# Keys and values of a four-layer transformer made in other stages, projections without GpSimd, sum tables laid out by partition

### What does this kernel compute?

```python
x = x + L0_xattn(_layernorm(x), ctx_1024, ctx_1024, ...)
x = x + L0_ffn(_layernorm(x), ...)     # 8 experts and a shared one, gated
x = x + L1_xattn(_layernorm(x), ctx_1024, ctx_1024, ...)
x = x + L1_ffn(_layernorm(x), ...)     # 8 experts, the best one, gelu
x = x + L2_xattn(_layernorm(x), ctx_1024, ctx_1024, mask, ...)
x = x + L2_ffn(_layernorm(x), ...)     # routing given as an input
x = x + L3_xattn(_layernorm(x), ctx_1024, ctx_1024, ...)   # rotary q and k
x = x + L3_ffn(_layernorm(x), ...)     # 64 experts, the best 8, 64 slots each

def xattn(q_in, k_in, v_in):           # 16 heads of 8 features
    q, k, v = q_in @ Wq.T + bq, k_in @ Wk.T + bk, v_in @ Wv.T + bv
    if layer == 3:
        q, k = q * cos + rotate_half(q) * sin, k * cos + rotate_half(k) * sin
    p = softmax(q k^T * scale + mask)  # per head and per sequence of 128
    return (p v) @ Wo.T + bo
```

### What was edited?

- Keys and values are made by `context_tensor`, `context_scalar` and, for layer 3, `context_vector`. Of the eight groups, six (EARLY) of layer 0 are made in `setup`, and six of layers 1 and 2 in `route` of layers 0 and 1. The other two are made at the head of `project` for layers 0 and 1, and in `places` for layer 2. All eight of layer 3 are made at the head of `routed_gelu`, its keys written over the context. ScalarE evicts them. The values' bias goes into the output bias by a small matmul.
- `project` keeps the queries. VectorE does the spreading over heads (one group instead of two, the second now in `attend`); in layer 3 ScalarE normalises and VectorE does the rotation with its addition.
- `setup` loads the first weights, then the context in four parts, then x; masks are converted at the end of layer 0's `project`. Means and variances are combined by `moments` in place of 32 aggregate instructions.
- The sum tables hold token t = 128 j + p in row 33 p + j, so `finish` reads 4 KB in a piece; `dispatch` computes that row.

```diff
...
+EARLY = NG - 2
 SUMS = 4
+SUM_PITCH = NT + 1
+NEAREST = float(3 * 2 ** 22)
...
+class Context:
+    def __init__(self, nc, c, layer, own, banks, first=0):
+        self.layer, self.rope, self.first = layer, layer == 3, first
+        self.k_psum, self.v_psum, self.k_kept, self.v_kept, self.k_ready = semaphores(
+            nc, c, f"c{layer}{first}", "kp vp kkept vkept k")
+        self.k_bank, self.other_bank, self.v_bank = banks
+        self.wk, self.wv = c.wa[:, layer, 1, :], c.wa[:, layer, 2, :]
+        if self.rope:
+            self.rot, = scratch(nc, own, f"c{layer}", dict(rot=([P, 2, GN], F32)))
+def context_tensor(nc, c, s, pe, g):
+    src = c.ctxT[:, (s.first + g) * GN:(s.first + g + 1) * GN]
+    k_bank, v_bank = s.k_bank[g % len(s.k_bank)], s.v_bank[g % len(s.v_bank)]
+    if g >= len(s.k_bank):
+        pe.wait_ge(s.k_kept, g + 1 - len(s.k_bank))
+    last = nc.tensor.matmul(k_bank, s.wk, src, start=True, stop=True)
+    if s.rope:
+        last = nc.tensor.matmul(s.other_bank[g % len(s.other_bank)], c.wrot[:, 1, :], src, start=True, stop=True)
+    last.then_inc(s.k_psum, 1)
+    if g >= len(s.v_bank):
+        pe.wait_ge(s.v_kept, g + 1 - len(s.v_bank))
+    for j in range(GT):
+        last = nc.tensor.matmul(v_bank[:, j * P:(j + 1) * P], src[:, j * P:(j + 1) * P], s.wv, start=True, stop=True)
+    last.then_inc(s.v_psum, 1)
+def context_scalar(nc, c, s, act, g):
+    k_bank, v_bank = s.k_bank[g % len(s.k_bank)], s.v_bank[g % len(s.v_bank)]
+    if not s.rope:
+        act.wait_ge(s.k_psum, g + 1)
+        nc.scalar.activation(c.keys[s.layer][:, (s.first + g) * GN:(s.first + g + 1) * GN], k_bank, ACT.Identity,
+                             bias=c.bcol[:, 2 * s.layer + 1:2 * s.layer + 2]).then_inc(s.k_kept, 1)
+    act.wait_ge(s.v_psum, g + 1)
+    nc.scalar.activation(c.values[s.layer][:, (s.first + g) * GT:(s.first + g + 1) * GT, :].rearrange("p j f -> p (j f)"), v_bank,
+                         ACT.Identity).then_inc(s.v_kept, 1)
+def turn(nc, c, n, rot, banks):
+    cos, sin = (c.rope[:, k:k + 1, :].to_broadcast([P, GT, P]) for k in range(2))
+    main, other = (bank.rearrange("p (j t) -> p j t", j=GT) for bank in banks)
+    nc.vector.scalar_tensor_tensor(rot[:, 0].rearrange("p (j t) -> p j t", j=GT), main, c.bcol[:, 6 + n:7 + n], cos,
+                                   ALU.add, ALU.mult)
+    return nc.vector.scalar_tensor_tensor(rot[:, 1].rearrange("p (j t) -> p j t", j=GT), other, c.bcol[:, 8 + n:9 + n],
+                                          sin, ALU.add, ALU.mult)
+def context_vector(nc, c, s, dve, g):
+    dve.wait_ge(s.k_psum, g + 1)
+    if g:
+        dve.wait_ge(s.k_ready, g)
+    turn(nc, c, 1, s.rot, (s.k_bank[g % 2], s.other_bank[g % 2])).then_inc(s.k_kept, 1)
+    dve.wait_ge(s.k_kept, g + 1)
+    dve.wait_ge(s.v_psum, g + 1)
+    nc.vector.tensor_tensor(c.keys[s.layer][:, g * GN:(g + 1) * GN], s.rot[:, 0], s.rot[:, 1], ALU.add).then_inc(s.k_ready, 1)
...
+    xt_bank, q_bank, other_bank = ([c.bank[n], c.bank[n + 1]] for n in (0, 2, 4))
+    bv_bank = c.bank[6]
+    c.qT = c.v.rearrange("p t f -> p (t f)")
+    c.qbd, c.kbd = scratch(nc, own, f"h{layer}", dict(qbd=([P, 2, 4, GN], F32), kbd=([P, 2, 4, GN], F32)))
...
...
+            def expand(wide_of, of):
+                for j in range(4):
+                    nc.vector.tensor_scalar(wide_of[:, 0, j, :], of[:, cols(0)], c.head_of[:, j:j + 1], None, ALU.mult)
+            if rope:
+                nc.vector.scalar_tensor_tensor(shift[:], c.mv[:, :, 0], -1.0, c.rstd[:], ALU.mult, ALU.mult
+                                               ).then_inc(shift_ready, 1)
+                for g in range(NG):
+                    dve.wait_ge(q_psum, g + 1)
+                    if g:
+                        dve.wait_ge(q_ready, g)
+                    turn(nc, c, 0, rot, (q_bank[g % 2], other_bank[g % 2])).then_inc(turned, 1)
+                    dve.wait_ge(turned, g + 1)
+                    nc.vector.tensor_tensor(c.qT[:, cols(g)], rot[:, 0], rot[:, 1], ALU.add).then_inc(q_ready, 1)
+            else:
+                for g in range(NG):
+                    normalize(g)
+            expand(c.kbd, c.keys[layer])
+            dve.wait_ge(q_ready, 1)
+            expand(c.qbd, c.qT)
+            if layer == 0:
+                dve.wait_ge(c.late_in, 16 * c.late_loads)
+                for n in range(3):
+                    last = nc.vector.tensor_copy(wide[:, n, :], c.bcol[:, 11 + n:12 + n].to_broadcast([P, P]))
+                last.then_inc(bv_wide, 1)
+                convert_masks(nc, c)
+                dve.wait_ge(bv_psum, 1)
+                nc.vector.tensor_tensor(c.brow[:, 1:4, :], c.brow[:, 1:4, :],
+                                        bv_bank[:, 0:3 * P].rearrange("p (n f) -> p n f", n=3), ALU.add)
 
         @block.scalar
         def _(act):
...
+            load_table(nc, c, ACT.Exp)
+            if layer < 2:
+                for g in range(NG - EARLY):
+                    context_scalar(nc, c, keys, act, g)
+            def normalize(g):
+                if g == 0:
+                    act.wait_ge(shift_ready, 1)
+                if g >= 2:
+                    act.wait_ge(xt_psum, g - 1)
+                for j in range(GT):
+                    t = g * GT + j
+                    last = nc.scalar.activation(xn[:, g % 2, j, :], c.x[:, t, :], ACT.Identity, bias=shift[:, t:t + 1],
+                                                scale=c.rstd[:, t:t + 1])
+                last.then_inc(xn_ready, 1)
...
...
+                nc.scalar.activation(c.qT[:, cols(g)], q_bank[g % 2], ACT.Identity, bias=bias).then_inc(q_ready, 1)
+            for g in range(NG + 1):
+                if rope and g < NG:
+                    normalize(g)
+                if rope and g >= 1:
+                    transposed(g - 1)
+                if not rope and g < NG:
+                    transposed(g)
+                if not rope and g >= 1:
+                    queries(g - 1)
 
         @block.tensor
         def _(pe):
+            if layer < 2:
+                for g in range(NG - EARLY):
+                    context_tensor(nc, c, keys, pe, g)
+            for i in range(NG + 1):
+                if i < NG:
+                    pe.wait_ge(xn_ready, i + 1)
+                    if i >= 2:
+                        pe.wait_ge(xt_ready, i - 1)
+                    for j in range(GT):
+                        last = nc.tensor.transpose(xt_bank[i % 2][:, j * P:(j + 1) * P], xn[:, i % 2, j, :], c.ident[:])
+                    last.then_inc(xt_psum, 1)
+                g = i - 1
+                if g >= 0:
+                    pe.wait_ge(xt_ready, g + 1)
+                    if g >= 2:
+                        pe.wait_ge(turned if rope else q_ready, g - 1)
+                    last = nc.tensor.matmul(q_bank[g % 2], wq, xnT[:, g % 2, :], start=True, stop=True)
+                    if rope:
+                        last = nc.tensor.matmul(other_bank[g % 2], c.wrot[:, 0, :], xnT[:, g % 2, :], start=True, stop=True)
+                    last.then_inc(q_psum, 1)
             if layer == 0:
...
+                pe.wait_ge(bv_wide, 1)
+                for n in range(3):
+                    last = nc.tensor.matmul(bv_bank[:, n * P:(n + 1) * P], wide[:, n, :], c.wa[:, n + 1, 3, :],
                                             start=True, stop=True)
-                last.then_inc(v_psum, 1)
-                pe.wait_ge(xt_ready, g + 1)
-                project_into(q_bank, g, wq, 0, xnT[:, g % 2, :], turned if rope else q_ready, q_psum)
+                last.then_inc(bv_psum, 1)
...
-                if not 2 <= g < NG:
+                if not 1 <= g < NG:
                     return
-                wide, of, freed, ready = ((c.kbd, c.kT, scores, keys_wide), (c.qbd, c.qT, st_psum, queries_wide))[k // 2]
-                if k % 2 == 0:
+                wide, of, freed, ready = ((c.kbd, c.keys[layer], scores, keys_wide), (c.qbd, c.qT, st_psum, queries_wide))[k // 2]
+                if k % 2 == 0 and g >= 2:
...
+        if layer < 2:
+            keys = Context(nc, c, layer + 1, own, ([c.bank[4], c.bank[5]], None, [c.bank[6], c.bank[7]]))
...
+            if layer < 2:
+                for g in range(2):
+                    context_scalar(nc, c, keys, act, g)
...
+            if layer < 2:
+                for g in range(2, EARLY):
+                    context_scalar(nc, c, keys, act, g)
...
+            if layer < 2:
+                for g in range(2):
+                    context_tensor(nc, c, keys, pe, g)
...
+            if layer < 2:
+                for g in range(2, EARLY):
+                    context_tensor(nc, c, keys, pe, g)
...
+        keys = Context(nc, c, 2, own, ([c.bank[4]], None, [c.bank[5]]), EARLY)
...
+            for g in range(NG - EARLY):
+                context_tensor(nc, c, keys, pe, g)
             pe.wait_ge(made, 2)
             flat = sel.rearrange("p g j e -> p (g j e)")
...
```

(114 more changed lines are left out.)

47 lines of the change are left out of this document (10 added, 37 removed).

### What does the profiler show before the change?

One profiled execution on the slowest core, in us unless ns is written; L12 is line 12 of the kernel. 1 busy time (PEld: TensorE's weight loads), 2 busy tenths in 40 slices (PEclk: granted clock), 3 DMA queues, 4 the chain that ended last, 5 costly groups with the idle time before them and its releaser, 6 DMA issues. The chain is left out here.

```text
span 1528.7 us, 37173 instructions
## 1 busy us (share of the span) xinstructions
PE 1202.3 (79%) x13655; PEld 809.2 (53%) x13655; DVE 911.8 (60%) x2234; ACT 603.5 (39%) x1508; POOL 531.7 (35%) x1037
## 2 busy tenths in 40 slices
PE   2999986998899975399189999966699995385630
PEld 1566655665566654399156656544356655254420
DVE  6577755555768865133564555548668865883325
ACT  1256652222356652266123444431146663052210
POOL 2145512000345510704432334201635521067850
PEclk9899995999899985599688999978889995595555
DMA  5000001900000011223100000010000002412329
GB/s 191 1 4 3 3 3 59 280 1 1 1 2 3 3 59 67 69 78 96 37 1 2 2 3 3 3 56 1 0 2 2 3 2 66 168 54 53 52 36 272
DMA packets 84170, 66.54 MB, mean 44 GB/s; under 512 B 10593, under 2 KB 80033, under 8 KB 82977
## 3 DMA queue, kind: packets, MB, share of 16 engines
q1 hardware_dynamic: 75808, 54.80, 11.7%
q0 software_dynamic: 8192, 9.45, 3.1%
HBM read 39.92 MB, written 24.30 MB: 42 GB/s over the span
## 5 line engine op out<-in xcount | busy, mean ns | idle before, releaser
L482 DVE TENSOR_REDUCE a_m<-psum 128x4 f32<-128x512 f32 x512 | 329.8, 686 | 218.5 <-PE psum L385 92.7
L524 ACT ACTIVATE a_pt<-psum 128x512 f32<-128x512 f32 x512 | 294.2, 601 | 267.2 <-PE psum L413 267.2
L369 PE MATMUL psum<-h_kbd,h_qT 32*128 32x512 f32 x1024 | 322.0, 679 | 23.9 <-PEq L183 21.6
L378 PE MATMUL psum<-h_qbd,h_kT 32*128 32x512 f32 x1024 | 306.7, 654 | 0.0
L569 POOL CAST max_parts<-a_m 128x16 bf16<-128x16 f32 x128 | 25.1, 196 | 365.4 <-DVE a_m L482 365.4
L422 PE MATMUL psum<-a_pt,v_x 128*32 128x128 f32 x4096 | 139.1, 277 | 1.0 <-ACT a_at L552 1.0
L369 PEld LDWEIGHTS psum<-h_kbd,h_qT 32*128 32x128 f32 x1024 | 91.9, 193 | 76.9 <-issue 47.7
L413 PEld LDWEIGHTS psum<-a_mt,minus_sb 32*128 32x128 bf16 x2048 | 86.5, 94 | 84.6 <-issue 69.8
L422 PEld LDWEIGHTS psum<-a_pt,v_x 128*32 128x32 f32 x4096 | 104.6, 110 | 14.8 <-issue 1.8
L413 PE MATMUL psum<-a_mt,minus_sb 32*128 32x128 bf16 x2048 | 109.2, 216 | 0.0
L378 PEld LDWEIGHTS psum<-h_qbd,h_kT 32*128 32x128 f32 x1024 | 86.4, 187 | 2.8 <-issue 1.6
(11 more groups left out here) (255 smaller groups left out, 2511.4 us busy)
## 6 DMA issues: line engine op xcount, KB each, us to landing
sum_rows<-zero_row SPq DMA_DIRECT2D x1, 8320.0 KB, 36.4
end_sums<-sum_rows SPq DMA_DIRECT2D x16, 512.0 KB, 7.3
w_up<-in_f_up SPq DMA_DIRECT2D x1, 4096.0 KB, 17.5
slots_x<-zero_row SPq DMA_DIRECT2D x2, 1536.0 KB, 10.2
e_xb<-slots_x SPq DMA_DIRECT2D x48, 64.0 KB, 1.9
slots_y<-e_y SPq DMA_DIRECT2D x48, 64.0 KB
w_w<-in_f_w SPq DMA_DIRECT2D x1, 2064.0 KB, 7.4
x_sb<-in_x SPq DMA_DIRECT2D x4, 512.0 KB, 6.2
```

The lines of the kernel that those rows point to most:

```text
L369: return nc.tensor.matmul(score_bank[job % 3], c.qT[r, tokens(t)], c.kbd[r, t // GT % 2, :, within(t)], start=True, stop=not masked)
L378: nc.tensor.matmul(turned_bank[job % 3], c.kT[r, tokens(t)], c.qbd[r, t // GT % 2, :, within(t)], start=True, stop=False)
L482: nc.vector.reduce_max(m[:, t % 2, 4 * r:4 * r + 4], score_bank[job % 3].rearrange("p (h k) -> p h k", h=4), AX).then_inc(maxed, 1)
L524: nc.scalar.activation(pt[:, t % 2, 4 * r:4 * r + 4, :].rearrange("p h q -> p (h q)"), turned_bank[job % 3], ACT.Exp, scale=scale).then_in ...
```

### How long did it take before?

| | |
|---|---|
| median of three runs | 1535.23 us (1532.59 to 1538.24) |
| the profiled execution, its own time | 1530.68 us |
| its span | 1528.7 us |
| TensorE matmul busy | 1202.3 us (79%) |
| TensorE weight load busy | 809.2 us (53%) |
| VectorE busy | 911.8 us (60%) |
| ScalarE busy | 603.5 us (39%) |
| GpSimd busy | 531.7 us (35%) |
| mean granted clock of TensorE | 0.846 |

### What happened to the run time?

Run time went down by 5.3%.

| | before | after |
|---|---|---|
| median | 1536.7 us, 4 runs | 1452.2 us, 4 runs (1449.6 to 1456.2) |
| ratio | | 0.9466, 95% interval 0.9438 to 0.9494 |
| the profiled execution, its own time | 1530.7 us | 1456.2 us |
| its span | 1528.7 us | 1454.4 us |
| VectorE busy | 911.8 us | 876.8 us |

The kernel is 5.3% faster, by 84.5 us; 60 were forecast. The two profiled executions lie only 74.3 us apart: the one of before is 6 us under its median, the one of after 4 us over its own.

What follows compares the result with a forecast made beforehand. The prediction held that projection blocks, with no engine full, keep attention's score matmuls waiting: 65 us saved there plus 6 at the end less 11 for moved work gives 60, so 1475 us, 8 in 10 between 1456 and 1496.

Steps and rivals of the forecast that it cites:

- GpSimd's part: Projections: the change takes out GpSimd's 2.7 us expansions per group of 512 tokens, and VectorE takes its place.
- The end: Final sums: four loads bound them, 2.2 us idle ahead of each 5.0 us of adds; 4 KB pieces save 6 us.
- About 1.8 us a group: Projections: what is left per group, normalise, transpose, query and evict, takes about 1.8 us, so 15 us.
- 3 us of spreading: Projections: expansion over heads adds some 3 us, by an estimate, to the 15 us of groups.
- 1.02 us pair of matmuls: Projections, per group: half of this pair was taken for keys that leave, the other half for queries that stay.
- savings of 11, 11, 14 and 29 us: Projections of layers 0 to 3: blocks fall to 20, 20, 17 and 28 us, saving 65 us together.
- The moved work is not free: Stages receiving moved work, setup and index arithmetic: 11 us lost in all.
- 2 us for each routing: The two routings, which take in moved key and value groups, lose 2 us each.
- 4 for the head of the gelu experts: Layer 3's eight groups, about 3 us each, begin some 10 us into TensorE's 33.4 us wait: 4 us lost.
- 2 for setup: Setup loses 2 us because inputs come behind the context.
- 1 for the index arithmetic: The index arithmetic loses 1 us.
- The strongest way to slower: Moved work wholly exposed, 75 us, and attention's granted clock down a hundredth: 1545 us; slower at all had chance 0.02.

### Why the forecast had the direction and cause, and missed the size

**The main cause.** The forecast put most of the gain in the projections, which held back the attention stages behind them, and most of that on keys and values leaving them. That is so: the four projections went from 157.2 to 87.4 us, 69.8 of the 74.3 us between the two profiled executions. With keys and values alone put back at the head of every projection the kernel took 1507.7 us, 55.5 more than the changed one. TensorE was then busy 27.15 of the 28.5 us of layer 2's block: the work was exposed because in that block it stands in line with the queries, and it is nearly hidden where the kernel would wait anyway.

**GpSimd's part** is the second cause. With GpSimd spreading over heads and adding the rotated queries again, and VectorE normalising in layer 3, the kernel took 1475.9 us, 23.7 more: 12.5 in layer 3's projection, 8.1 in the other three, the rest outside them. Four spreads of 2.69 us stood at the end of layer 3's block, where VectorE now makes two, of 1.67 us each. The forecast had this inside its totals.

**The end.** It was to save 6 us, because four loads per part bounded the sums and 4 KB pieces would lift that. It saved 8.1 in the profiles, and putting the layout back alone cost 8.6: besides the 2.2 us ahead of each part, the first addition began 1.9 us sooner after the first issue. Undone one at a time the three parts cost 55.5 + 23.7 + 8.6 = 87.8 us, for 84.5 measured. No kernel had all three undone, and the orders differ from those of the kernel before: the projections alone grew by 57.4 and 20.6 us, 78.0 together, where the change had saved 69.8. That the sum comes so close is in part chance.

**The steps that failed.** The measured 1452.2 us lies under the lower bound of 1456.

- "About 1.8 us a group" for what is left of a projection, with 3 us of spreading behind it. It was 1.30 us in layer 2: transposes, queries and the two evictions overlap, and TensorE, busy without a gap, set the rate (ScalarE needs 0.59 + 0.69). A sum along the chain priced a pipeline's latency as its rate. The spreading ran beside the last groups and ended at 758.8 us, before the last eviction at 759.8. The forecast also took the 1.02 us pair of matmuls for half keys, half queries; in the kernel before it stood for the queries alone, and the keys had a pair of their own, so 1.02 + 1.05 us of TensorE's work left each group. Forecast were savings of 11, 11, 14 and 29 us in layers 0 to 3; they were 11.6, 14.0, 16.0 and 28.2, so 69.8 and not 65.
- "The moved work is not free": 2 us for each routing, 4 for the head of the gelu experts, 2 for setup, 1 for the index arithmetic, 11 in all. Setup cost 0.8 us and the first three expert stages 5.8, the fourth was 0.4 shorter: 6.2 in all. Mis-sized was above all the head, which grew by 0.5 us, from 23.4 to 23.9: the last of eight groups, 2.61 us each and not 3, ended on VectorE at 616.5 us, when the first block's transpose began at 616.6. With the keys and values of layers 1 to 3 left out altogether the median was 1452.0 us, over executions from 1440.9 to 1460.7: what the moved work costs in all lies within that scatter.
- The 2 us of each routing, in the same sum, came close to the 2.3 us of layer 0's experts with routing and the 3.1 of layer 1's, but as the net of things that the forecast had not named. Up to the first reduction over the scores the routings became shorter, by 0.2 us in layer 0 and 1.7 in layer 1, as the granted clock rose from 0.50 to 0.64 and 0.65. Eight small routing matmuls took 1.71 us before and, right behind the moved groups, 0.96. The Trainium skill, "TensorE: Matmul & The Clock Gate", part 1, says that the array's clock is throttled by default and that activity releases it; these rows agree. Behind the scores the work was exposed: the last evictions held up the next block by 1.0 and 0.9 us; in layer 0 the first expert matmuls then waited for GpSimd, the pair of the next group ran at 1.8 to 1.9 us instead of 1.02, and 1.5 us more were lost; in layer 1 the counting of tokens stood behind two moved groups, which made VectorE wait 4.16 us instead of 1.84.
- The level of the measurement. The forecast subtracted stage times of one execution from the median. The profile of before was 6 us quicker than its median and that of after 4 us slower, and these 10 us are why stage sums of 74 and medians 84.5 us apart can both be true. Attention, left at zero, differed by 2.6 us in total but by +4.3 to -4.1 in a layer, as its granted clock went from 0.96 to 0.93 in the one and from 0.95 to 0.97 in the other. The 24.5 us between 60 and 84.5 are then 4.8 of the projections, 4.8 of the moved work, 2.1 of the end, 2.6 of attention and 10.2 of the level, all with the same sign. The last of them is the largest and is, as far as the runs show, scatter between executions and no part of the mechanism: the kernel before had medians of 1533.4 and 1535.0 us in the two later sets of runs, which would make the gain 81 to 83 us.

The strongest way to slower, moved work wholly exposed and the clock lower in attention, did not come about: the work was nearly hidden, and the mean granted clock rose from 0.846 to 0.862.

### What carries over to other kernels?

Work that depends on nothing in its stage belongs in the wait of another stage: look for the long waits on data movement or on small serial steps, and price the moved work by what is left of that wait. Within the stage, put it behind the instructions that the stage's own chain waits for: two groups ahead of the counting matmuls cost 2.3 us. Price a pipelined loop by its busiest engine per item, not by the sum of its chain. When part of a change is undone alone, look first for an order that only the undo has: one group more of lead took a block from 70.0 to 43.2 us.

### What did the runs show of the hardware?

- An instruction of VectorE can wait out a whole instruction of GpSimd. In the kernel with GpSimd back, of four normalising instructions of 0.34 us, one took 1.29 us beside a 1.30 us addition on GpSimd, so a group took 2.05 instead of 1.12 us; without GpSimd none took over 0.35. The Trainium skill, "SBUF — State Buffer", "Who interferes with whom", says that the two share a port pair under an exclusive lock, held for the whole instruction; the durations agree.
- TensorE at a low granted clock can take more work for nothing. In layer 0's routing, up to the first reduction over the scores, it was busy with matmuls for 22.7 us instead of 20.1 at a granted clock of 0.64 instead of 0.50, and the stretch was 0.2 us shorter; in layer 1's 22.0 instead of 20.1, and 1.7 us shorter. The gain did not outlast the stretch: the stages as a whole took 2.3 and 3.1 us longer. Whether taking the work away costs time elsewhere is not shown. The kernel without it had the lower mean clock, 0.838 to 0.854, and an equal median, but its runs lay 20 us apart.
- Sixteen loads of 512 KB took 25.7 us to issue in pieces of 512 B and 9.2 us in pieces of 4 KB, and the last stage moved 331 GB/s instead of 263 on average. That lets VectorE's 20 us of additions bound the stage, not the loads.
